# First solve split between VectorE and GpSimd, with VectorE's factor rows and updates in PSUM

## The edit

The first batch's solve is split by columns. GpSimd takes the 16 columns of the fourth token block through the whole elimination and substitution, with a power of -1 for the reciprocal, and signals `solved_last`; it does so before it builds `Vm` and `Vr`. VectorE keeps 48 columns (GV). Its factor row of step k lies in PSUM bank 2 or 3 by turns, the right-hand column in bank 4, the update products in banks 5 to 7; ScalarE copies each factor row to `U` (two copies per step), placed between parts of its own work, and VectorE waits for the copy of two steps ago before it writes a bank again. The second batch's `front` thus has 2 banks in place of 4. The key split `kxS`, formerly three GpSimd operations, becomes a second ScalarE activation for each quarter and one VectorE subtraction (`key_rows`), with the memset of its last rows moved to the front of the kernel; the subtraction stands between the scans and the elimination. The second batch's solve is as before.

```diff
+        GV = G - H
...
+        minus = sb("minus", [P, H])
...
-            return FRONT[1].index(item) % 4 if b else FIRST_BANKS[item]
+            return FRONT[1].index(item) % 2 if b else FIRST_BANKS[item]
+
+        def factor_row(k):
+
+            row = PS[:, 2 + k % 2, 0:(DH - k) * GV].rearrange("p (j g) -> p j g", g=GV)
+            return row, PS[:, 2 + k % 2, DH * GV:(DH + 1) * GV]
+
+        first_y = PS[:, 4, 0:DH * GV].rearrange("p (i g) -> p i g", g=GV)
+        first_upd = PS[:, 5:8, :].rearrange("p b n -> p (b n)")
...
+                    if b == 0 and t == TB - 1:
+                        pe.wait_ge(s["solved_last"], 1)
...
+            pe.wait_ge(s["factors_kept"], DH - 1)
...
+            def factors(ks):
+
+                for k in ks:
+                    row, _ = factor_row(k)
+                    act.wait_ge(s["factors_ready"], k + 1)
+                    copy(U[:, k, k:DH - 1, 0:GV], row[:, 0:DH - 1 - k, :], "act_chain")
+                    copy(first_y[:, k, :], row[:, DH - 1 - k, :], "factors_kept")
...
+                    factors(range(0, 1))
...
-                    step(A(kx[0:96, qd, :], PS[0:96, 6 - qd % 2, 0:B * C], ACT.Identity,
-                           bias=cols_sb[0:96, 3 + NQ + qd:4 + NQ + qd]), "kx_sb")
+                    A(kxS[0:96, qd, :], PS[0:96, 6 - qd % 2, 0:B * C], ACT.Identity,
+                      bias=cols_sb[0:96, 3 + NQ + qd:4 + NQ + qd]).then_inc(s["kxH_ready"], 1)
+                    step(A(kx[32:64, qd, :], PS[32:64, 6 - qd % 2, 0:B * C], ACT.Identity,
+                           bias=cols_sb[32:64, 3 + NQ + qd:4 + NQ + qd]), "kx_sb")
...
+            factors(range(1, 2))
...
+                    if b == 0 and qd:
+                        factors((range(2, 3), range(3, 4), range(4, 6))[qd - 1])
...
+                if b == 0:
+                    factors(range(6, DH - 1))
...
+            step(Gp.memset(f(kxS[96:P]), 1.0))
...
-            pool.wait_ge(s["kx_sb"], NQ)
-            step(Gp.tensor_copy(kxS[0:96], kx[0:96]))
-            step(Gp.memset(f(kxS[96:P]), 1.0))
-            step(Gp.tensor_tensor(kxS[32:64], kx[32:64], f(kxS[32:64]), ALU.subtract), "kxS_ready")
+            pool.wait_ge(s["m_ready"], NM)
+            Ml, Ul = M[:, :, :, GV:], U[:, :, :, GV:]
+            for k in range(DH):
+                n = DH - 1 - k
+                step(Gp.tensor_tensor(rpiv[:, GV:], Ml[:, k, k, :], minus[:], ALU.pow))
+                step(Gp.tensor_tensor(Ul[:, k, k:, :], Ml[:, k, k + 1:, :], bc(rpiv[:, GV:], 1, n + 1), ALU.mult))
+                if n:
+                    upd = tmp[:, 512:512 + n * (n + 1) * H].rearrange("p (i j g) -> p i j g", i=n, j=n + 1)
+                    step(Gp.tensor_tensor(upd, bc(Ml[:, k, k + 1:DH, :], 2, n + 1), bc(Ul[:, k, k:, :], 1, n), ALU.mult))
+                    step(Gp.tensor_tensor(Ml[:, k + 1:, k + 1:, :], Ml[:, k + 1:, k + 1:, :], upd, ALU.subtract))
+            yl = Ul[:, :, DH - 1, :]
+            for j in range(DH - 1, 0, -1):
+                upd = tmp[:, 512:512 + j * H].rearrange("p (i g) -> p i g", i=j)
+                step(Gp.tensor_tensor(upd, Ul[:, 0:j, j - 1, :], bc(yl[:, j, :], 1, j), ALU.mult))
+                step(Gp.tensor_tensor(yl[:, 0:j, :], yl[:, 0:j, :], upd, ALU.subtract))
+            pool.wait_ge(s["qinv_ready"], 1)
+            step(Gp.tensor_tensor(xsol[:].rearrange("p (g i) -> p i g", i=DH)[:, :, GV:], yl,
+                                  bc(qinv[:, 0, GV:], 1, DH), ALU.mult), "solved_last")
...
+            def key_rows():
+
+                dve.wait_ge(s["kx_sb"], NQ)
+                dve.wait_ge(s["kxH_ready"], NQ)
+                tt(kxS[32:64], kx[32:64], f(kxS[32:64]), ALU.subtract, "kxS_ready")
+
+            def eliminate_first(k):
+
+                n = DH - 1 - k
+                row, rp = factor_row(k)
+                if k == DH - 1:
+                    row, rp = first_y[:, k:, :], PS[:, 4, DH * GV:(DH + 1) * GV]
+                    dve.wait_ge(s["factors_kept"], k)
+                elif k >= 2:
+                    dve.wait_ge(s["factors_kept"], k - 1)
+                step(V.reciprocal(rp, M[:, k, k, 0:GV]), "eliminated" if k == DH - 1 else "dve_chain")
+                tt(row, M[:, k, k + 1:, 0:GV], bc(rp, 1, n + 1), ALU.mult)
+                cut = k + 1 + (n // 2 if n >= 4 else n)
+                for i0, i1 in ((k + 1, cut), (cut, DH)):
+                    ni, nj = i1 - i0, DH + 1 - i0
+                    if not ni:
+                        continue
+                    upd = first_upd[:, 0:ni * nj * GV].rearrange("p (i j g) -> p i j g", i=ni, j=nj)
+                    tt(upd, bc(M[:, k, i0:i1, 0:GV], 2, nj), bc(row[:, i0 - 1 - k:, :], 1, ni), ALU.mult,
+                       "factors_ready" if i1 == DH else "dve_chain")
+                    tt(M[:, i0:i1, i0:, 0:GV], M[:, i0:i1, i0:, 0:GV], upd, ALU.subtract)
+
+            def substitute_first():
+
+                for j in range(DH - 1, 0, -1):
+                    upd = tmp[:, 0:j * GV].rearrange("p (i g) -> p i g", i=j)
+                    tt(upd, U[:, 0:j, j - 1, 0:GV], bc(first_y[:, j, :], 1, j), ALU.mult)
+                    tt(first_y[:, 0:j, :], first_y[:, 0:j, :], upd, ALU.subtract)
+                dve.wait_ge(s["qinv_ready"], 1)
+                tt(xsol[:].rearrange("p (g i) -> p i g", i=DH)[:, :, 0:GV], first_y,
+                   bc(qinv[:, 0, 0:GV], 1, DH), ALU.mult, "solved")
...
+            key_rows()
             states_copied(0)
             for k in range(DH):
-                eliminate(0, k)
-            substitute(0)
+                eliminate_first(k)
+            substitute_first()
```

More of the change, by code:

```diff
@@ L198, in decoder_layer @@
         ox_sb xt_ready on_ready onT_ready onT_sb xy_ready x2_ready x2T_ready x2H_ready x2L_ready lg_ready xsq_ready
-        m_zero w4_diff w4_ready g_ready gT_ready gT_sb acc_in_ready acc_init keysq_ready key_ready kE_sb kx_ready kx_sb
+        m_zero w4_diff w4_ready g_ready gT_ready gT_sb acc_in_ready acc_init keysq_ready key_ready kE_sb kx_ready kxH_ready kx_sb
         vx_ready vx_sb rc_ready ks_ready v_ready cE_ready kxS_ready ws_ready gslot_ready
-        dve_chain act_chain pool_chain h_ready gelu_ready y_ready y_sb last_y_ready kept_done acc_done out_done fin_ready"""
+        dve_chain act_chain pool_chain factors_ready factors_kept solved_last h_ready gelu_ready y_ready y_sb last_y_ready kept_done acc_done out_done fin_ready"""
         s = {n: sem(n) for n in names.split()}
@@ L877, in rep_copies @@
                 act.wait_ge(s["solved"], b)
+                act.wait_ge(s["solved_last"], b)
                 for n in range(KEPT, NR):
@@ L1020, in _ @@
             Gp.memset(onesq[:], 1.0)
+            Gp.memset(minus[:], -1.0)
             Gp.memset(f(Kr[:]), 0.0)
@@ L1194, in eliminate @@
                 if 0 in parts:
-                    step(V.reciprocal(rpiv[:], M[:, k, k, :]), "eliminated" if k == DH - 1 else "dve_chain")
+                    step(V.reciprocal(rpiv[:], M[:, k, k, :]))
                     tt(U[:, k, k:, :], M[:, k, k + 1:, :], bc(rpiv[:], 1, n + 1), ALU.mult)
```

## What the kernel has to compute

```python
h_kk = fexp * h_kk + jnp.einsum('bhi,bhj->bhij', bkt, kt)
h_kv = fexp * h_kv + jnp.einsum('bhi,bhj->bhij', bkt, vt)
A = h_kk + diag_lamb
qs = cg_solve(A, qt, CG_ITERS)          # 30 steps of conjugate gradients on 8x8, so A qs = qt
ot = jnp.einsum('bhi,bhij->bhj', qs, h_kv)
...
og = o * gate
og = og * rsqrt(mean(og * og) + NORM_EPS)
out = (og * norm_weight) @ Wo
```

## Where the time went without the edit

| | before |
|---|---|
| time, median of 3 runs (lowest, highest) | 414.57 us (414.09, 414.63) |
| time of the profiled execution, its span | 412.63 us, 410.8 us |
| TensorE matmul busy, share of the span | 351.3 us, 85% |
| VectorE | 275.1 us, 67% |
| ScalarE | 203.6 us, 50% |
| GpSimd | 122.5 us, 30% |

### Profiler output for the unedited kernel

How to read it: one execution, slowest core, us unless ns; L and a number is a source line. 1 busy time by engine, 2 the same in 40 slices (tenths; PEclk the granted TensorE clock), 3 DMA queues, 4 the chain that set the end, 5 groups by cost and what they waited for, 6 DMA issues and landing times. The chain is left out here.

```text
span 410.8 us, 6038 instructions
## 1 busy us (share of the span) xinstructions
PE 351.3 (85%) x1992; PEld 262.3 (64%) x1992; DVE 275.1 (67%) x521; ACT 203.6 (50%) x345; POOL 122.5 (30%) x111
## 2 busy tenths in 40 slices
PE   8996601877979779999997988999999999999994
PEld 4362100222533559999866677459989999999994
DVE  3899999887998899999869776364552322313215
ACT  3572691015347574545458424674856444444442
POOL 5809600000400017645321223003232443434400
PEclk9999655999999999999999989999899999999998
DMA  6000000000410001223111111001131313223221
GB/s 186 26 2 2 0 0 0 0 0 0 104 51 2 2 1 53 94 61 103 53 52 54 51 51 53 0 19 36 51 99 58 103 51 103 83 71 103 62 66 27
DMA packets 17110, 19.82 MB, mean 48 GB/s; under 512 B 6440, under 2 KB 8384, under 8 KB 17088
## 3 DMA queue, kind: packets, MB, share of 16 engines
q1 hardware_dynamic: 17088, 19.55, 15.9%
HBM read 19.01 MB, written 0.52 MB: 48 GB/s over the span
## 5 line engine op out<-in xcount | busy, mean ns | idle before, releaser
L622 PEld LDWEIGHTS PS<-wrep,hid 128*128 128x128 f32 x1024 | 134.8, 193 | 11.1 <-issue 1.4
L905 ACT ACTIVATE hid<-PS,b_sb 128x512 f32<-128x512 f32 x128 | 87.3, 687 | 104.6 <-PE PS L610 104.2
L622 PE MATMUL PS<-wrep,hid 128*128 128x128 f32 x1024 | 136.3, 277 | 0.2 <-ACT hid L905 0.2
L1072 POOL TENSOR_TENSOR w1H<-wrep,onesq 128x512 fp32r<-128x512 f32 x32 | 45.3, 1415 | 248.7 <-PE PS L610 191.7
L608 PE MATMUL PS<-x2H,w1H 128*128 128x512 f32 x128 | 61.9, 484 | 0.0
L1337 DVE SCALAR_TENSOR_TENSOR x<-PS,gslot,x 128x128 f32<-128x128 f32 x56 | 15.8, 344 | 60.2 <-PE PS L622 60.2
L609 PE MATMUL PS<-x2L,w1H 128*128 128x512 f32 x128 | 50.7, 396 | 0.0
L610 PE MATMUL PS<-x2H,w1L 128*128 128x512 f32 x128 | 50.7, 396 | 0.0
L1074 POOL TENSOR_TENSOR w1L<-wrep,w1H 128x512 fp32r<-128x512 f32 x32 | 46.0, 1437 | 2.5
L416 PE MATMUL PS<-xT_sb,wrep 128*128 128x512 f32 x52 | 27.3, 634 | 21.5 <-issue 21.1
L416 PEld LDWEIGHTS PS<-xT_sb,wrep 128*128 128x128 f32 x52 | 9.5, 203 | 29.9 <-issue 28.3
(11 more groups left out here) (235 smaller groups left out, 491.2 us busy)
## 6 DMA issues: line engine op xcount, KB each, us to landing
wrep<-in_w1T SPq DMA_DIRECT2D x32, 256.0 KB, 2.7
wrep<-in_w2T SPq DMA_DIRECT2D x32, 256.0 KB, 2.6
xT_sb<-in_xT SPq DMA_DIRECT2D x2, 256.0 KB, 2.6
x_sb<-in_xTok SPq DMA_DIRECT2D x1, 512.0 KB
b_sb<-in_b1T SPq DMA_DIRECT2D x32, 2.0 KB, 2.4
out<-x_sb SPq DMA_DIRECT2D x2, 256.0 KB, 2.8
xw_sb<-in_xw SPq DMA_DIRECT2D x1, 256.0 KB, 4.3
wqkv_sb<-in_wqkv SPq DMA_DIRECT2D x1, 192.0 KB, 2.4
```

What stands on the lines that cost most here:

```text
L622: last = mm(PS[:, y_bank(u) if bank is None else bank, t * P:(t + 1) * P], hid[:, u % 2, c, t * P:(t + 1) * P], w2_sb[:, u % 2, c, :], sta ...
L905: A(hid[:, u % 2, c, :], PS[:, h_bank(b, n), :], ACT.Gelu, bias=b1_sb[:, u % 2, c:c + 1]).then_inc(s["gelu_ready"], 1)
L1072: Gp.tensor_tensor(chunks(w1H), chunks(w1_sb), bc(onesq[:], 1, FC), ALU.mult).then_inc(wh_ready[k], 1)
```

## Forecast, written ahead of the run

VectorE's serial first-batch solve was taken as the bound: 38.8 us become about 31.8, plus 1 us waits, starting near 42.6 instead of 39.33, ending near 75.5. The gain of about 2.5 us gives 412.2 us, range 409.0 to 415.6.

## Timing with the edit

Slower: a run takes 1.4% more time than it did.

| | before | after |
|---|---|---|
| time, median of 4 runs (lowest, highest) | 414.33 us (412.92, 414.63) | 419.63 us (418.47, 420.02) |
| ratio, 95% interval | | 1.0136 [1.0103, 1.0169] |
| time of the profiled execution, its span | 412.63 us, 410.8 us | 419.77 us, 418.0 us |
| VectorE busy | 275.1 us | 265.2 us |
| GpSimd busy | 122.5 us | 155.7 us |

The 40 slices of the profile after (a slice is 10.45 us) show the exchange: VectorE's full stretch is shorter and ends in a 0 (slice 8), while GpSimd, which before was idle in slices 6 to 10, is busy for 8 or 9 tenths of slices 4 to 8.

A forecast was written before the change was run, and what follows sets the result against it.

The forecast's parts named there:

- GpSimd's solve at 26 us, done before 70 us and off the path: GpSimd's 16 columns in the first batch's solve: 45 operations at about 2.2 ns per element, some 26 us, not delaying the kernel.
- a long power as a way to the other side: One of three alternatives making the first solve end near 81 us, kernel about 417.5 us; chance of slower overall 0.21.
- The sum: First batch's solve: later elimination start plus VectorE's shortened solve gives an end near 75.5 us, a gain of about 2.5 us.
- the size of VectorE's gain: VectorE's first-batch solve with 48 columns in place of 64: its own 38.8 us become about 31.8.
- The waits: VectorE's waits for ScalarE's copies of the factor rows in the first batch's solve: 1 us added.
- the late start: First batch's elimination starts near 42.6 us instead of 39.33, from GpSimd beside the last scans and VectorE's 1.4 us key subtraction.
- the solve's end moves the kernel's end: A shift of the first batch's solve end on VectorE should reach the end of the kernel nearly whole.
- a solve that ends near 75.5 us: VectorE's first-batch solve ending near 75.5 us instead of 78.15: a gain of about 2.5 us, kernel 412.2 us.

## Looking back

### Why the prediction was wrong, and where it was right

**The main cause.** The next stage needs the solution of all four token blocks, transposed by TensorE. After the change that stands behind two late chains, and taking either one away left the whole loss standing. GpSimd's block ends at 83.23 us, because its eight reciprocals, written as powers of -1, take 2.90 us each, 23.2 us in all. This is what came last in the changed kernel: the last transpose started at 83.28 us in place of 78.20. Close behind, TensorE's queue holds the transposes until 80.5 us. ScalarE, which now also copies VectorE's factor rows and whose own work has two PSUM banks in place of four, finishes the second batch's query norm at 73.18 us in place of 63.39, and the first of three replication products that stand in front of the transposes now needs the PSUM bank that the norm is read from. With the powers out, this queue even ended at 84.4 us, since GpSimd's updates then met VectorE's scans and delayed VectorE, ScalarE and the norm by some 3.8 us. The whole change measured 419.63 us. With the powers alone replaced by multiplications by zero of 0.22 us (the fourth block's solution is then left out) the kernel took 419.86 us, with the norm moved forward alone 419.99 us, with both 411.82 us, where the kernel before took 413.87 us. So the split does shorten the solve, and these two ends together cost some 8 us.

**The failed term: GpSimd's solve at 26 us, done before 70 us and off the path.** All of its operations were priced at some 2.2 ns per element, the rate of one large subtraction. It began at 32.93 us, measured 50.3 us and ended at 83.23 us, last of all; without the 23.2 us of the powers that leaves 27.1 us, two stretches of waiting for VectorE included. The powers were taken at the same rate, although no row of the profile before showed one: 16 elements at 2.2 ns, with some 0.2 us of start, make 0.24 us, and they took 2.90. The Trainium skill (GPSIMD Engine Reference, section 3.1, Elementwise) gives about 2.6 cycles per element for a `tensor_tensor` at 1.2 GHz, from an addition measured there; that makes 2.2 ns, an estimate. The trace agrees for products and differences (896 and 672 elements took 2.07 and 1.60 us, 2.1 ns for each element between them) and shows some 160 ns for each element of a power. The prediction did name a long power as a way to the other side, at 417.5 us, but weighed it low.

**The step that was missing: who else must be ready.** The sum followed VectorE's end to the transposes and left out TensorE's in-order queue, and what ScalarE does for it. Before, three replication products and three warming products ran from 70.43 to 77.41 us, started by the end of the elimination, 0.7 us ahead of the solution; the third of the replication products needed the bank of the query norm, but the norm had been done since 63.39 us. After, the norm is done 6.4 us behind the end of the elimination, and `% 2` for `% 4` in the bank choice of the diff gives its bank to the first product. The profile after names the wait: 19.30 us of TensorE's idle time end by ScalarE's `qinv`. With the norm moved forward and the banks left as they are, the products started at 66.52 us, as soon as the elimination had ended; so it is the late norm that makes the wait. How much of the lateness comes from ScalarE's copies and how much from the two banks was not tried. For the order of the queue alone there is an estimate from the rows: with the third product in that bank, as before, it and the warming products would still start at 73.3 us and end near 77.7 (a third of 4.80 us, and 2.74), 3 us earlier than now and later than VectorE's solution at 73.42.

**Right: the size of VectorE's gain.** The forecast was 31.8 us for the solve itself; it measured 34.67 us from 38.75 to 73.42 us, of which 3.13 us are waits, so 31.5 us of its own. The waits were put at 1 us. Rows and products in PSUM cost VectorE no more than in SBUF, and beside a GpSimd that was busy 8 or 9 tenths of the time its operations kept their reckoned lengths (960 elements in 1.16 us).

**Half right: the late start.** The elimination was forecast at 42.6 us, since GpSimd and VectorE operations with two SBUF operands hold each other. In the changed kernel it started at 38.75 us, for the first power ran from 32.93 to 35.86 us and did not hold the two scans beside it (1.21 and 1.22 us). With the powers out, GpSimd's updates came early enough to meet the scans, and the start was 42.56 us. The Trainium skill says of GpSimd's SBUF interfaces (GPSIMD Engine Reference, section 1, Specifications) that they are shared with VectorE, with contention for VectorE instructions with two SBUF inputs. The traces agree for products and differences: a scan of 1.22 us took 2.98 beside a GpSimd product of 2.06 us. For the power they do not: the scans beside it kept their 1.21 and 1.22 us.

**Right: the solve's end moves the kernel's end.** The kernel's median time less the start of the last transposes in its profiled execution is 335.7 us before (413.87 - 78.20), 336.4 after, 335.4 without the powers, 335.6 with the norm moved too, 337.2 with the norm moved alone and 336.7 with powers of 4 columns. With the profiled executions' own times it is 334.4 us before, 336.5 after and 334.3 with both taken away: the shift reaches the end, with up to 2 us more behind the transposes where they are late. And the forecast for a solve that ends near 75.5 us, 412.2 us, is close to what the kernel without the powers and with a free queue measured: transposes at 76.23 us, 411.82 us.

### What to carry to other kernels

Work moved to another engine has to be priced operation by operation on that engine; one operation without a row in the profile can outweigh all the others, here eight small powers nearly as much as all the rest of a solve. Where several engines meet, list for the meeting point every chain that must arrive, the in-order queue in front of the waiting instruction among them: with two chains late by about the same, taking one away shows nothing, and only taking both away shows what the change is worth. When an engine is given more work in the middle of its order, look up what stands behind it there and who waits for that: here, with copies put between ScalarE's own work and fewer banks for it, a norm of 0.6 us was done 9.8 us later, past the moment at which TensorE's queue needed it. When PSUM banks are pressed together as well, look up the last reader of each bank and where it stands in its own engine's order.

### What the runs showed of the hardware that was not expected

- A GpSimd power of fp32 tensors took 2.90 us for 16 elements per partition and 1.01 us for 4, and a multiplication of 16 elements 0.22 us.
- A GpSimd power with two SBUF operands did not hold VectorE's scans (1.21 and 1.22 us beside a power of 2.93), while a product of 896 elements and a difference of as many did (2.98 and 3.00 us). The other way round a scan held a power: in the run with powers of 4 columns one that came up during a held scan took 1.82 us in place of 1.01. Why the power does not hold a scan was not tried.
- TensorE's granted clock fell in a stretch in which it had not fallen before. The rows are windows of 4 us (window, its length, busy time of TensorE, its weight loads, VectorE, ScalarE and GpSimd with counts, granted clock, share and GB/s of the transfers), first before, then after:

```profile
108.00:112.00 4.00, 3.92 (x16) 2.29 (x14) 3.72 (x6) 1.17 (x2) 2.27 (x2) 1.00 0.37 93
```

```profile
108.00:112.00 4.00, 4.00 (x12) 2.87 (x12) 2.42 (x4) 1.17 (x2) 1.98 (x2) 0.57 0.46 136
```

0.57 is a mean between 1.00 (2.4 GHz) and 0.50 (1.2 GHz). In front of it, from 104 to 108 us, TensorE was busy for 2.22 of 4 us after and for 3.92 before. The two profiles' spans differ by 7.2 us where the medians differ by 5.3; the profiled execution of before, at 412.63 us, was 1.7 us faster than the median of 414.33, and this stretch may add some of the rest. The loss does not hang on this fall: with the norm moved forward alone the granted clock from 108 to 112 us was 1.00, and the kernel took 419.99 us. What makes the clock fall there was not tried.
